# The second attention's register path: three additions and a scaling moved to GpSimd, two copies moved to ScalarE

## The diff under test

In the second attention n_add is done by GpSimd, with an added wait for the steps before it, and the copies of n_eT and n_sum are done by ScalarE. VectorE keeps n_max, the reciprocal of n_eT, which now waits for the exponential, and n_o. The addition and the halving of reg go to GpSimd for all steps but those marked batch 1 (the odd batch behind the last turn); steps of the odd batch inside a turn are marked batch -1 and go to GpSimd too. The projection (y) and the statistics stay on VectorE.

```diff
--- before.py
+++ after.py
@@ -942,6 +942,15 @@
                                 act.wait_ge(g["n_o_read"], up("n_o_read", step))
                                 nc.scalar.activation(ext[:], ext[:], ACT.Exp, scale=SCALE, bias=xm[:], accum_out=xsum[:]
                                                      ).then_inc(g["n_exp"], 1)
+                            elif kind == "n_eT":
+                                act.wait_ge(g["n_eT_psum"], thru("n_eT_psum", step))
+                                act.wait_ge(g["n_o_psum"], up("n_o_psum", step))
+                                nc.scalar.copy(eT[:], st[:, banks[0], 0:NB * XQ]).then_inc(g["n_eT_read"], 1)
+                            elif kind == "n_sum":
+                                act.wait_ge(g["reg_step"], up("reg_step", step))
+                                act.wait_ge(g["n_sum_psum"], thru("n_sum_psum", step))
+                                nc.scalar.copy(o_neg[:, step.batch % 2, :], st[0:REG, banks[0], 0:D]
+                                               ).then_inc(g["n_sum_read"], 1)
                             elif kind == "sx":
                                 act.wait_ge(g["sx_psum"], thru("sx_psum", step))
                                 nc.scalar.copy(sx_all[:, batch, :], st[0:XQ, banks[0], :]).then_inc(g["sx_read"], 1)
@@ -997,14 +1006,6 @@
                                 nc.vector.tensor_tensor(dst, o4[:, :, :, 0:HD],
                                                         rec[:].unsqueeze(3).to_broadcast([128, NB, 4, HD]),
                                                         ALU.mult).then_inc(g["o_done"], 1)
-                            elif kind == "n_add":
-
-                                par = step.batch % 2
-                                dve.wait_ge(g["qk_late%d" % par], up("qk_late%d" % par, step))
-                                dve.wait_ge(g["n_eT_psum"], up("n_eT_psum", step))
-                                apart(dve)
-                                nc.vector.tensor_tensor(ext[:], sx_all[:, batch, :], pen[:, par, :], ALU.add
-                                                        ).then_inc(g["n_step"], 1)
                             elif kind == "n_max":
 
                                 steps = Steps(dve, g["n_step"], up("n_step", step))
@@ -1015,9 +1016,7 @@
                                 steps.settle()
                                 steps.done(nc.vector.tensor_scalar(xm[:], xm[:], SCALE, None, ALU.mult))
                             elif kind == "n_eT":
-                                dve.wait_ge(g["n_eT_psum"], thru("n_eT_psum", step))
-                                dve.wait_ge(g["n_o_psum"], up("n_o_psum", step))
-                                nc.vector.tensor_copy(eT[:], st[:, banks[0], 0:NB * XQ]).then_inc(g["n_eT_read"], 1)
+                                dve.wait_ge(g["n_exp"], up("n_exp", step))
                                 nc.vector.reciprocal(xsum[:], xsum[:]).then_inc(g["n_step"], 1)
                             elif kind == "n_o":
                                 dve.wait_ge(g["n_step"], up("n_step", step))
@@ -1026,12 +1025,7 @@
                                 nc.vector.scalar_tensor_tensor(out=w80[:], in0=st[0:XQ, banks[0], 0:D], scalar=xsum[:],
                                                                in1=bd_c, op0=ALU.mult, op1=ALU.mult
                                                                ).then_inc(g["n_o_read"], 1)
-                            elif kind == "n_sum":
-                                dve.wait_ge(g["reg_step"], up("reg_step", step))
-                                dve.wait_ge(g["n_sum_psum"], thru("n_sum_psum", step))
-                                nc.vector.tensor_copy(o_neg[:, step.batch % 2, :], st[0:REG, banks[0], 0:D]
-                                                      ).then_inc(g["n_sum_read"], 1)
-                            elif kind == "reg" and not causal:
+                            elif kind == "reg" and not causal and step.batch == 1:
 
                                 o = o_turn[0:REG, step.batch % 2, 0, :]
                                 dve.wait_ge(g["o_done"], up("o_done", step))
@@ -1188,6 +1182,24 @@
                                 pool.wait_ge(g["pow_done"], up("pow_done", step))
                                 pool.wait_ge(g["xn_ready"], thru("xn_ready", step))
                                 clear_keys(pool)
+                            elif kind == "n_add":
+
+                                par = step.batch % 2
+                                pool.wait_ge(g["qk_late%d" % par], up("qk_late%d" % par, step))
+                                pool.wait_ge(g["n_eT_psum"], up("n_eT_psum", step))
+                                pool.wait_ge(g["n_step"], up("n_step", step))
+                                apart(pool)
+                                nc.gpsimd.tensor_tensor(ext[:], sx_all[:, batch, :], pen[:, par, :], ALU.add
+                                                        ).then_inc(g["n_step"], 1)
+                            elif kind == "reg" and not causal and step.batch != 1:
+
+                                o = o_turn[0:REG, step.batch % 2, 0, :]
+                                pool.wait_ge(g["o_done"], up("o_done", step))
+                                pool.wait_ge(g["n_sum_read"], up("n_sum_read", step))
+                                apart(pool)
+                                nc.gpsimd.tensor_tensor(o, o, o_neg[:, step.batch % 2, :], ALU.add).then_inc(g["reg_step"], 1)
+                                pool.wait_ge(g["reg_step"], up("reg_step", step) + 1)
+                                nc.gpsimd.tensor_scalar(o, o, 0.5, None, ALU.mult).then_inc(g["reg_step"], 1)
                             elif kind in ("y_stats1", "xn_stats1"):
                                 pool.wait_ge(g["dve_step"], thru("dve_step", step))
                                 raise_half(rstd, "pow_done")
```

## The computation

```python
def masked_attn(tok_mask):
    key_mask = jnp.concatenate([jnp.ones((Bx, REG), bool), tok_mask], axis=1)
    l = jnp.where(key_mask[:, None, None, :], logits, -jnp.inf)
    a = jax.nn.softmax(l, axis=-1)
    return jnp.einsum('bhqk,bkhd->bqhd', a, v)
x_pos = masked_attn(pos)
x_neg = masked_attn(~pos)
reg_out = (x_pos[:, :REG] + x_neg[:, :REG]) * 0.5
tok_out = jnp.where(pos[:, :, None, None], x_pos[:, REG:], x_neg[:, REG:])
out = jnp.concatenate([reg_out, tok_out], axis=1).reshape(Bx, Nx, Cx)
return out @ W_proj + b_proj

x = L0_attn_x
x = x + _layernorm(_L0_attn_ref(_layernorm(x), ...))   # causal
x = x + _layernorm(_L0_ffn_ref(_layernorm(x), ...))    # the two classes
```

## The kernel as it stood

| | before |
|---|---|
| median of 3 runs | 951.55 us |
| runs | 951.55, 942.24, 951.58 us |
| the profiled execution | 954.39 us |
| span of the profile | 952.7 us |
| busy in the span: PE, DVE, ACT, POOL | 83%, 73%, 62%, 34% |
| PE, DVE, ACT, POOL busy in 600 to 640 us | 36.66, 35.40, 30.13, 9.24 us |
| granted clock of PE in 560 to 880 us | 0.96 to 1.00 |

### Its profile

How to read it: one execution, slowest core, us unless ns; L and a number is a source line. 1 busy time by engine, 2 the same in 40 slices (tenths; PEclk the granted TensorE clock), 3 DMA queues, 4 the chain that set the end, 5 groups by cost and what they waited for, 6 DMA issues and landing times. The chain is left out here.

```text
span 952.7 us, 19670 instructions
## 1 busy us (share of the span) xinstructions
PE 792.2 (83%) x6789; PEld 350.6 (37%) x6789; DVE 694.0 (73%) x1215; ACT 590.3 (62%) x1161; POOL 326.2 (34%) x623
## 2 busy tenths in 40 slices
PE   2489988988888988899832399999998999999994
PEld 1244544444444544445330023333332333333332
DVE  5376676776768676676554599898989898989942
ACT  2156665665665666457621068777777778787882
POOL 5164355445554544435333010131313131313020
PEclk8689999999999999889965579999999999999997
DMA  6442324124252322402052030303030303020000
GB/s 173 109 118 64 74 65 118 50 61 114 68 134 57 94 79 60 118 2 68 3 132 74 6 74 3 75 14 75 14 75 13 75 14 74 14 75 14 2 14 12
DMA packets 51999, 58.96 MB, mean 62 GB/s; under 512 B 9062, under 2 KB 43830, under 8 KB 51894
## 3 DMA queue, kind: packets, MB, share of 16 engines
q1 hardware_dynamic: 50460, 56.52, 24.3%
q10 hardware_dynamic: 1440, 1.18, 0.5%
HBM read 29.48 MB, written 27.30 MB: 60 GB/s over the span
## 5 line engine op out<-in xcount | busy, mean ns | idle before, releaser
L987 DVE TENSOR_REDUCE nm<-work 128x2 f32<-128x1024 f32 (+1 forms) x448 | 496.1, 1139 | 132.5 <-PE work L714 94.1
L876 ACT ACTIVATE E<-st 128x512 f32<-128x512 f32 (+1 forms) x864 | 442.3, 582 | 186.2 <-PE st L739 91.6
L758 PE MATMUL pv<-E,vpad 128*32 128x256 f32 x2048 | 165.6, 397 | 1.9 <-ACT E L876 0.6
L712 PE MATMUL work<-kk,qpad 98*128 98x128 bf16 (+3 forms) x512 | 126.6, 312 | 21.1 <-DVE nm L987 14.7
L704 PE MATMUL work<-kk,qpad 50*128 50x512 bf16 x512 | 119.0, 408 | 26.5 <-DVE nm L987 19.6
L739 PE MATMUL st<-qpad,kk 101*128 101x256 bf16 (+3 forms) x512 | 110.0, 313 | 30.5 <-ACT E L876 19.3
L733 PE MATMUL st<-qpad,kk 53*128 53x512 bf16 x512 | 127.7, 390 | 4.3 <-DMA qpad<-mT 2.0
L1146 POOL TENSOR_SCALAR_AFFINE_SELECT E<-E 128x512 f32<-128x512 f32 x128 | 81.6, 638 | 139.3 <-ACT E L876 139.1
L714 PE MATMUL work<-tri_sb,id 128*128 128x128 bf16 x512 | 100.6, 225 | 0.0
L767 PE MATMUL pv<-E,vpad 128*32 128x512 f32 (+3 forms) x1024 | 97.5, 454 | 1.6 <-ACT E L876 1.0
L1161 POOL CAST nms<-nm 128x16 bf16<-128x16 f32 x64 | 13.0, 202 | 224.5 <-DVE nm L987 224.4
(11 more groups left out here) (121 smaller groups left out, 823.1 us busy)
## 6 DMA issues: line engine op xcount, KB each, us to landing
q_scr<-parts SPq DMA_DIRECT2D x192, 64.0 KB, 2.1
qpad<-q_scr SPq DMA_DIRECT2D x64, 192.0 KB, 4.9
k_scr<-parts SPq DMA_DIRECT2D x180, 64.0 KB, 2.0
kk<-k_scr SPq DMA_DIRECT2D x16, 384.0 KB, 6.6
kk<-k_scr SPq DMA_DIRECT2D x32, 192.0 KB, 5.9
x_all<-x SPq DMA_DIRECT2D x8, 256.0 KB, 4.9
out<-x_all SPq DMA_DIRECT2D x8, 256.0 KB, 2.3
qpad<-mT SPq DMA_DIRECT2D x64, 6.0 KB
```

Of the source, the lines that this page charges most:

```text
L712: mm = nc.tensor.matmul(o, qpad[0:MAX_ROW, par, c, h, i * 128:(i + 1) * 128], kk[0:MAX_ROW, par, p * S:p * S + keys], start=True, stop=False)
L758: mm = nc.tensor.matmul(pv[32 * h:32 * h + VW, cut], vpad[:, par, kb, 4 * c + h, :], E[:, kb, h, cut], start=(kb == 0 and step.use == 0), ...
L876: nc.scalar.activation(E[:, kb, heads[0]:heads[-1] + 1, 0:queries], src, ACT.Exp, scale=SCALE).then_inc(g["exp_done"], 1)
L987: nc.vector.tensor_reduce(dst, src, AX.X, ALU.max, negate=True).then_inc(g["max_done"], 1)
```

## On the chip

Slower: a run takes 0.79% more time than it did.

| | before | after |
|---|---|---|
| median of 20 runs | 948.74 us | 955.13 us |
| range of the runs | 938.87 to 955.38 us | 949.64 to 960.39 us |
| ratio after / before | | 1.0079, 95% interval 1.0053 to 1.0106 |
| span of the profile | 952.7 us | 954.0 us |

The kernel became slower by 0.8%: the medians differ by 6.4 us, and the ratio, in which fast runs are compared with fast runs, makes it some 7.5 us (5.0 to 10.1). The profiled execution of before (954.39 us) was one of its longest, so the two spans differ by less than the medians do. TensorE's clock is not the reason: over an execution its mean was 0.93 of full speed in both kernels.

What follows compares the result with a forecast made beforehand. The prediction took VectorE to bound the second attention, TensorE close behind. Of about 17 us taken off VectorE, about half, 8 us, was to come out: 951.5 - 8 = 943.5 us, between 931 and 956.

Steps and rivals of the forecast that it cites:

- VectorE sets the pace: Second attention: VectorE bounds the time, TensorE close behind; 35 of 227 reductions wait, and reductions take 267.2 of 340 us.
- the term of 8 us: Second attention: about half of the roughly 17 us taken off VectorE comes out as kernel time, 8 us.
- the lateness of the register rows on GpSimd: Output transposes wait for register rows queued behind GpSimd's split of the maxima; TensorE might stand 1.5 us in each batch.
- TensorE's waits bound the gain: Second attention: TensorE can give back at most 11.8 us of waits for reductions plus part of 25.6 us at weight loads.
- ScalarE has room for the two copies: Second attention: ScalarE gets 6 us in all, is three quarters busy and waits for TensorE there anyway.
- a copy on ScalarE frees its bank sooner: Copy behind a transpose: its bank of the ring is freed sooner than by a copy queued behind a 1.214 us reduction.
- GpSimd takes 1.2 us for the addition and has room: Second attention's moved additions: about 1.2 us each on GpSimd, estimated from 1.275 us for an equally long sum, with room.
- The way to the other side: Strongest way to a slower kernel: late register rows plus held-up n_max, near 960 us; slower by over 1% had chance 0.15.
- the additions on GpSimd holding up n_max: Second attention: additions moved to GpSimd delay n_max; together with 1.5 us TensorE stalls per batch, the time ends near 960 us.

## Review

### Why the kernel got slower, and the prediction missed it

The prediction was 943.5 us, 8 us less than the 951.5 us of three runs. The ratio went the other way, by about as much (1.0079). Two of its steps failed: that VectorE sets the pace, and, by that, the term of 8 us that was to come out. A third thing, the lateness of the register rows on GpSimd, was named as a way to a slower kernel but stood in the sum at nothing; it measured 6.1 us.

**The main cause.** Adding and halving the five register rows moved to GpSimd, behind its split of the maxima. Since an engine works its queue in order, the rows came about 1 us too late, and TensorE stood at the output transposes: 6.1 us in 6 of 7 places over the span, a wait that the kernel before doesn't have. It is most of the loss of some 7.5 us and lies within its interval (5.0 to 10.1 us). Moved alone, the register rows made the kernel slower by 0.69% (0.37 to 1.00%). With everything else of the change and the register rows on VectorE the ratio was 0.9996 (0.9968 to 1.0024). With the register rows on GpSimd, as slow as in the changed kernel, but ahead of the split in its queue, it was 1.0001 (0.9980 to 1.0021). The changed kernel had 1.0079 (1.0053 to 1.0106).

The period of a batch in the traces points the same way. Each is from one execution, and kernels whose medians agree differ by some 0.6 us in it; the two kernels with the rows behind the split lie above all others. It is the mean of six intervals between the starts of the projection's bias addition, from the first batch's to the seventh's:

| kernel | first start | seventh start | period |
|---|---|---|---|
| before | 614.51 us | 907.35 us | 48.8 us |
| the change | 611.30 us | 909.69 us | 49.7 us |
| register rows alone on GpSimd | 609.89 us | 908.01 us | 49.7 us |
| the two copies alone on ScalarE | 612.25 us | 905.97 us | 49.0 us |
| the change, register rows on VectorE | 611.65 us | 901.65 us | 48.3 us |
| the change, register rows ahead of the split | 608.87 us | 900.87 us | 48.7 us |

**That VectorE sets the pace, with TensorE close behind.** This step failed. It was read from the reductions that start without a wait (192 of 227) and from 267.2 us of reductions in 340. A full queue of VectorE shows only that it is kept supplied, as long as TensorE, in its own order, isn't stopped by it. With reductions over half the keys VectorE did 135 us less, and the kernel gained 16.4 us. TensorE was busy 302.83 of 320 us before, and 314.56 with the short reductions. VectorE was not idle by much either: with three more additions of 0.9 us on it in each batch, one behind the other, the kernel lost 35 us (3.9%). So what holds is that TensorE's order of work sets the pace, that VectorE keeps up with little to spare, and that taking work off it gives back only what TensorE waits for it. The Trainium skill (Perfetto Trace Analysis, Identifying the Most-Contended Engine) warns that the busy share of matmuls is not a good measure of TensorE's headroom. The rows here agree: at a share of 95% the shorter reductions still brought 16.4 us. The waits settled it: TensorE's for the reductions, 11.8 us in 340, were the larger part of what the short reductions gave back.

**That about half of what VectorE loses comes out, 8 us.** This failed as a result of the first step. The addition and the two copies, 13.2 us of VectorE's time, brought nothing that can be measured (0.9996, 0.9968 to 1.0024); the two copies alone brought nothing either (1.0002, 0.9971 to 1.0033). The reason is in where TensorE waits. Six waits of 1.29 to 1.30 us, 7.8 of the 11.8 us, stand right behind the statistics of the output, which the change leaves on VectorE; a smaller one stands in each batch behind n_max, the maxima of the registers' side path, which also stay there. Timelines of TensorE alone, before and after:

```profile
771.10 0.39 PE L704 MATMUL work<-kk,qpad 50*128 50x512 bf16 x2 [1.29 <-DVE nm L987]
...
781.92 0.39 PE L704 MATMUL work<-kk,qpad 50*128 50x512 bf16 x2 [0.39 <-DVE nm L987]
```

```profile
817.15 0.39 PE L704 MATMUL work<-kk,qpad 50*128 50x512 bf16 x2 [1.30 <-DVE nm L996]
...
827.92 0.39 PE L704 MATMUL work<-kk,qpad 50*128 50x512 bf16 x2 [0.34 <-DVE nm L996]
```

Only in two batches did the moved addition show. There it had taken 1.5 us instead of 0.68, beside an addition on GpSimd, and the wait behind n_max was 0.91 and 0.86 us; in the changed kernel it is 0.34 us:

```profile
634.23 0.39 PE L704 MATMUL work<-kk,qpad 50*128 50x512 bf16 x2 [0.91 <-DVE nm L987]
```

```profile
628.96 0.39 PE L704 MATMUL work<-kk,qpad 50*128 50x512 bf16 x2 [0.34 <-DVE nm L996]
```

In all, TensorE's wait for the reductions fell by 1.5 us in 340 (11.8 to 10.3), which is too little to be measured in the times. The rest of what VectorE was spared lay where TensorE did not wait for it, and became VectorE's own waiting (20.9 to 28.4 us with the register rows ahead of the split in GpSimd's queue; 33.4 us in the changed kernel, where TensorE's new wait adds 5). The prediction did say that TensorE's waits bound the gain; it did not ask in which slots they stand.

**That ScalarE has room for the two copies.** Right as far as it goes. ScalarE stands 5.3 us for TensorE ahead of the copy of the five rows, and with the two copies alone moved the ratio was 1.0002, so this costs nothing that can be measured. That a copy on ScalarE frees its bank sooner, as the prediction argued, brought nothing either.

**That GpSimd takes 1.2 us for the addition and has room.** The size was right (1.153 us). Room on average was there too, 34% busy before and 36% after. But the register rows needed the engine at one moment, and at that moment its queue held 1.5 us of a split that nobody was waiting for. The Trainium skill (GPSIMD Engine Reference, Elementwise — side-by-side cycle accounting) gives 1.96 times VectorE's time for an addition of 2048 elements a partition. Here, with 512, it was 1.152 against 0.678 us, 1.7 times, and for the five rows 0.445 against 0.269 us, again 1.7 times.

**The way to the other side.** The prediction named the right mechanism for a slower kernel: the register rows behind the split, with TensorE standing at the transposes. It gave it 1.5 us a batch and, with the additions on GpSimd holding up n_max as well, 960 us, and slower by over 1% a chance of 0.15. The wait was 1.0 us in six places; n_max was not held up (VectorE had no wait ahead of it). It decided the case, because the gain that stood against it was nothing. The measured 955.13 us lies inside the range of 931 to 956 us, at its upper edge, but on the other side of the kernel before than forecast; that the range holds it, and that its change falls under "within 1%" (chance 0.45), is no credit to the sum. What was needed for a better weight was in the trace before: in one batch GpSimd's split ran from 658.29 to 659.82 us, and the transposes began at 660.19 us. Two operations that took VectorE 0.5 us could not fit into the 0.4 us between them.

### What to carry to other kernels

Before work is moved off an engine that looks full, list the waits of the engine behind it by their place in the loop, and count as gain only those that stand right behind the moved work. That an engine has slack for less work says nothing on whether it has slack for more. Before work is moved onto an engine that looks idle, see what is in front of it in that engine's queue at the moment when its result is due: a small urgent operation goes ahead of a long one that is not due, and here that order alone was worth the whole 0.8%. What an idle engine has on average does not say that it is free then.

### What the runs showed of the hardware

**A stall of TensorE can cost more than itself.** From 560 to 880 us each fall of the clock (from 1.00 to 0.50, 2.4 to 1.2 GHz) came during or shortly behind one of TensorE's long waits for VectorE, of 1.29 us or longer, in every kernel that was traced; but not each such wait brought one (two of six before, three of six after, one of six with everything of the change but the register rows). Before the change, the wait of 1.29 us that ended at 720.39 us was one such (the columns are stretch, its length, busy time and count of PE, PEld, DVE, ACT and POOL, granted clock, DMA share and GB/s):

```profile
719.00:720.40 1.40, 0.11 (x6) 0.04 (x2) 1.40 (x3) 0.64 (x2) 1.03 (x1) 1.00 0.00 0
720.40:722.00 1.60, 1.60 (x14) 0.47 (x16) 1.60 (x2) 0.93 (x2) 0.35 (x2) 0.67 0.00 0
722.00:724.00 2.00, 2.00 (x16) 0.35 (x16) 1.73 (x2) 1.15 (x3) 1.51 (x6) 0.50 0.00 0
```

With stalls of 2.35 us, brought by four additions in a row on VectorE, it fell for up to 10 us, and the kernel lost 35 us for 21.7 us of added work. With VectorE's reductions over half the keys, where TensorE had no long wait for VectorE, the clock stayed at 1.00 throughout 560 to 880 us. The Trainium skill (TensorE: Matmul & The Clock Gate, What's actually happening) says that the throttled state is the default and that activity releases it; these rows agree.

**An addition on VectorE more than doubles while GpSimd adds.** The addition of 80 x 512 takes 0.68 us alone; beside GpSimd's residual addition of 128 x 512 it took 1.50 us, while GpSimd's took its usual 1.27 us. Timelines before, VectorE and then GpSimd:

```profile
628.02 1.50 DVE L1006 TENSOR_TENSOR ext<-sx_all,pen 80x512 f32<-80x512 f32 x1
...
727.01 1.46 DVE L1006 TENSOR_TENSOR ext<-sx_all,pen 80x512 f32<-80x512 f32 x1
```

```profile
627.70 1.27 POOL L1206 TENSOR_TENSOR x_all<-x_all,y_sb 128x512 f32<-128x512 f32 x1
...
726.65 1.27 POOL L1206 TENSOR_TENSOR x_all<-x_all,y_sb 128x512 f32<-128x512 f32 x1
```

By the Trainium skill (GPSIMD Engine Reference, Specifications) the two engines contend for SBUF when a VectorE instruction has two SBUF inputs, as this one has; the trace agrees. In both batches where the two met before the change, VectorE's addition ended 0.55 us behind GpSimd's (629.52 against 628.97 us; 728.47 against 727.92 us), which is less than the 0.68 us that it takes alone: as if most of it had stood until GpSimd was done. This is read from two places alone and was not tested.
